# Keys times values behind the second values, and row transfers two at a time, in a linear-attention kernel

### What does this kernel compute?

```python
def _favor_phi(x, omega):
    x = x * D_HEAD ** (-0.25)
    u = jnp.einsum('bhsd,dm->bhsm', x, omega)
    nrm = 0.5 * jnp.sum(x * x, axis=-1, keepdims=True)
    phi = jnp.concatenate([jnp.exp(u - nrm), jnp.exp(-u - nrm)], axis=-1)
    return phi * M_FEAT ** (-0.5)
...
kv = jnp.einsum('bhclm,bhcld->bhcmd', Kc, Vc)
kv_pre = jnp.cumsum(kv, axis=2) - kv
...
scores = jnp.where(mask, jnp.einsum('bhcim,bhcjm->bhcij', Qc, Kc), 0.0)
num = jnp.einsum('bhcij,bhcjd->bhcid', scores, Vc) + jnp.einsum('bhcim,bhcmd->bhcid', Qc, kv_pre)
den = scores.sum(-1) + jnp.einsum('bhcim,bhcm->bhci', Qc, ks_pre)
out = num / (den[..., None] + ATT_EPS)
...
a = jnp.einsum('bsd,de->bse', a, Wo[l]) + bo[l]
h1 = _layer_norm(out + a, g1[l], be1[l])
y = jax.nn.relu(jnp.einsum('bsd,df->bsf', h1, W1[l]) + bf1[l])
y = jnp.einsum('bsf,fd->bsd', y, W2[l]) + bf2[l]
out = _layer_norm(h1 + y, g2[l], be2[l])
...
return x + _L0_attn_ref(xn, ...) + _L0_ffn_ref(xn, ...)
```

### Which lines change?

Keys times values now stand behind the second values on TensorE, and the state additions behind the second division on VectorE. All eight transfers of unit p are issued in one loop once the logits of the unit ahead are done: each as soon as its operand is there, and, for each of two groups of rows i, once the one before it has landed, so at most two at a time. The semaphores that count them are by i instead of by row of `pairs`.

```diff
--- before.py
+++ after.py
@@ -132,7 +132,7 @@
 
         names = """const_loaded q_rows_summed weights_loaded rows_summed om_ready bsq_ready vbd_set cum_set
             x_loaded0 x_loaded1 stats0 mv0 vep0 rstd0 z0_ready z0_transposed x0_dim x0_tok
-            projected operands_ready paired0 paired1 paired2 paired3 logits_ready features_ready q_masked v_projected v_stored
+            projected operands_ready paired0 paired1 logits_ready features_ready q_masked v_projected v_stored
             k_transposed ktok_stored scores_ready pw_ready kv_ready state_added state_ready
             attended den_ready rden_ready att_ready att_transposed adim_stored
             o_projected t1_ready stats1 mv1 vep1 rstd1 z1_ready z1_transposed h1_scaled h1_ready h1_dim_ready
@@ -253,25 +253,8 @@
                 ck.wait(f"back_loaded{b % 2}", b // 2, 16, 16)
                 sp.dma_start(out_v[b, :, :, :], blocks(x_tok[:, b, :])).then_inc(s["out_stored"], 16)
 
-            def set_beside(u, j):
-
-
-                for term in range(2):
-                    src = (qk, sq)[term]
-                    ck.wait("operands_ready", u, 4, 2 * j + term + 1)
-                    for i in range(NG):
-                        row = 32 * (2 * j + i) + 16 * term
-                        sp.dma_start(pairs[row:row + 16, :, :], src[HC * i:HC * (i + 1), j, :])\
-                            .then_inc(s[f"paired{2 * j + i}"], 16)
-
             load_layer(0)
             for g in steps:
-                if g.f is not None:
-
-                    ck.wait("logits_ready", g.f - 1, 4, 4)
-                    if g.a is not None:
-                        ck.wait("scores_ready", g.a, 8, 4)
-                    set_beside(g.f, 1)
                 if g.pre is not None and g.pre + 1 < NB and g.pre >= 1:
                     ck.wait("z0_ready", g.pre - 1, 1, 1)
                     load_x(g.pre + 1)
@@ -304,10 +287,19 @@
                     store_result(g.i - 3)
                 if g.p is not None:
 
+
                     ck.wait("logits_ready", g.p - 1, 4, 4)
-                    if g.a is not None:
-                        ck.wait("attended", g.a, 2, 2)
-                    set_beside(g.p, 0)
+                    for j in range(2):
+                        for term in range(2):
+                            src = (qk, sq)[term]
+                            ck.wait("operands_ready", g.p, 4, 2 * j + term + 1)
+                            for i in range(NG):
+                                row = 32 * (2 * j + i) + 16 * term
+
+                                if 2 * j + term > 0:
+                                    ck.wait(f"paired{i}", g.p, 64, 32 * j + 16 * term)
+                                sp.dma_start(pairs[row:row + 16, :, :], src[HC * i:HC * (i + 1), j, :])\
+                                    .then_inc(s[f"paired{i}"], 16)
             store_result(U - 1)
             sp.wait_ge(s["e_stored0"], 8 * NB)
             sp.wait_ge(s["e_stored1"], 8 * NB)
@@ -355,7 +347,7 @@
                 ck.wait("pw_ready", f - 1, 8, 8)
                 for row in range(4):
                     rows4 = slice(32 * row, 32 * row + 32)
-                    ck.wait(f"paired{row}", f, 32, 32)
+                    ck.wait(f"paired{row % 2}", f, 64, 32 * (row // 2) + 32)
                     for c in range(4):
                         last = mm(X[32 * c:32 * c + 32, row, :], om[rows4, f // NB, :], pairs[rows4, c, :], start=True, stop=True,
                                   tile_position=(32 * row, 32 * c))
@@ -529,10 +521,10 @@
                 if g.b is not None:
                     hidden(g.b, 0, g.pieces[0])
                     hidden(g.b, 1, g.pieces[1])
+                if g.a is not None:
+                    attend_values(g.a, 1)
                 if g.f is not None:
                     keys_values(g.f)
-                if g.a is not None:
-                    attend_values(g.a, 1)
                 if g.b is not None:
                     hidden(g.b, 2, g.pieces[2])
                     hidden(g.b, 3, g.pieces[3])
@@ -553,7 +545,7 @@
                 l = f // NB
                 ck.wait("projected", f, 2, j + 1)
                 for i in range(NG):
-                    ck.wait(f"paired{2 * j + i}", f - 1, 32, 32)
+                    ck.wait(f"paired{i}", f - 1, 64, 32 * j + 16 * term + 16)
                 from_bank = bank_of["kq"[j], f][:, :]
                 if term == 0:
                     act.activation(qk[:, j, :], from_bank, ACT.Identity, bias=vec[:, l, V_BK + j:V_BK + j + 1])\
@@ -800,10 +792,10 @@
                     dve.wait_ge(s[f"x_loaded{g.pre % 2}"], 16 * (g.pre // 2 + 1))
                     ck.wait("z0_ready", g.pre - 1, 1, 1)
                     norm_stats(xin[:, g.pre % 2, :], 0, lambda: ck.wait("stats0", g.pre, 4, 4), "stats0", "mv0")
+                if g.a is not None:
+                    divide(g.a, 1)
                 if g.f is not None:
                     add_states(g.f)
-                if g.a is not None:
-                    divide(g.a, 1)
                 if g.c is not None:
                     ck.wait("rstd2", g.c, 1, 1)
                     if g.c <= U - NB:
```

### Where does the old version spend its time?

The page is one execution under the profiler, slowest core; times in us unless marked ns, Lnnn a source line. Parts: engine busy times, 40 slices in busy tenths (PEclk is TensorE's granted clock), DMA queues, the critical chain, the costliest instruction groups (busy, mean ns, idle before and its releaser), DMA issues.

```text
span 2502.6 us, 135613 instructions
## 1 busy us (share of the span) xinstructions
PE 2209.3 (88%) x60744; PEld 1752.3 (70%) x60744; DVE 1719.8 (69%) x5549; ACT 1213.4 (48%) x2033; POOL 951.9 (38%) x1025
## 2 busy tenths in 40 slices
PE   4788899898988988999899989898989988988896
PEld 3666676676777776777777767676777776777776
DVE  2567686677777766777777667677777767666664
ACT  2444555455454545455454545454545454443542
POOL 3355654242424242434242424242424242222324
PEclk8899999999999999999999999999999999999999
DMA  6333232232323242324324223233223322324340
GB/s 108 49 55 61 50 59 44 47 72 43 57 46 54 44 75 37 63 39 60 51 49 76 43 48 52 46 54 69 50 47 52 51 48 50 71 56 76 55 79 28
DMA packets 114259, 138.35 MB, mean 55 GB/s; under 512 B 15248, under 2 KB 62992, under 8 KB 113680
## 3 DMA queue, kind: packets, MB, share of 16 engines
q1 hardware_dynamic: 113680, 129.67, 29.9%
HBM read 20.56 MB, written 8.39 MB: 12 GB/s over the span
## 4 chain that ended last, share of the span: by engine, by line
PE 80%; issue 10%; DVE 6%; POOL 3%; DMA 1%; SPq 0%; ACT 0%; POOLq 0%; DVEq 0%; ACTq 0%
PE G L338 22%; PE G L474 12%; PE B L435 9%; PE X L393 8%; PE B L424 5%; PE G L367 4%; PE X L360 4%; PE G L375 4%; PE G L459 3%; PE G L452 3%; DVE pw L677 3%; PE G L408 3%; PE G L445 1%; DVE z L669 1%; POOL x_tok L880 1%
## 5 line engine op out<-in xcount | busy, mean ns | idle before, releaser
L677 DVE TENSOR_TENSOR pw<-X,cst 128x512 f32<-128x512 f32 x768 | 476.5, 679 | 99.3 <-PE X L393 98.3
L559 ACT ACTIVATE qk<-G,vec 128x512 f32<-128x512 f32 x192 | 132.0, 687 | 784.6 <-PE G L338 779.4
L586 ACT ACTIVATE relu<-G,vec 128x512 f32<-128x512 f32 x384 | 263.8, 687 | 398.5 <-PE G L338 379.0
L338 PE MATMUL G<-h_dim,w 128*128 128x256 f32 (+1 forms) x1378 | 437.6, 465 | 0.9 <-ACT h_dim L616 0.9
L435 PE MATMUL B<-vbd,pw 128*32 128x18 f32 x24576 | 273.1, 189 | 183.8 <-issue 183.8
L880 POOL TENSOR_TENSOR x_tok<-z,r 128x512 f32<-128x512 f32 x96 | 123.6, 1287 | 765.6 <-DVE z L669 765.6
L435 PEld LDWEIGHTS B<-vbd,pw 128*32 128x32 f32 x24576 | 252.9, 113 | 192.7 <-issue 192.5
L474 PE MATMUL G<-w,relu 128*128 128x128 f32 x3072 | 384.0, 278 | 0.9 <-ACT relu L586 0.8
L474 PEld LDWEIGHTS G<-w,relu 128*128 128x128 f32 x3072 | 357.8, 192 | 17.3 <-issue 16.2
L338 PEld LDWEIGHTS G<-h_dim,w 128*128 128x128 f32 x1378 | 280.4, 217 | 70.8 <-issue 25.4
L393 PE MATMUL X<-qm,kf 32*64 32x128 f32 x12288 | 258.5, 281 | 48.1 <-issue 28.2
(11 more groups left out here) (69 smaller groups left out, 3393.3 us busy)
## 6 DMA issues: line engine op xcount, KB each, us to landing
pairs<-qk SPq DMA_DIRECT2D x384, 128.0 KB, 4.0
pairs<-sq SPq DMA_DIRECT2D x384, 128.0 KB, 4.4
xin<-in_x SPq DMA_DIRECT2D x16, 256.0 KB, 4.1
xe<-in_x SPq DMA_DIRECT2D x16, 256.0 KB, 4.9
result<-res SPq DMA_DIRECT2D x16, 256.0 KB, 4.6
xin<-result SPq DMA_DIRECT2D x16, 256.0 KB, 5.0
result<-x_tok SPq DMA_DIRECT2D x16, 256.0 KB, 5.0
w<-in_W SPq DMA_DIRECT2D x12, 256.0 KB, 5.0
```

What stands on the lines that cost most here:

```text
L338: last = mm(to[:, k * n:(k + 1) * n], coef, src[:, k * n:(k + 1) * n], start=True, stop=True)
L586: act.activation(relu[:, k, :], bank_of[("h0", "h1", "h2", "h3")[k], b][:, :], ACT.Relu, bias=vec[:, b // NB, V_BF1 + k:V_BF1 + k + 1]).th ...
L677: v.tensor_tensor(pw[:, m, row, :].rearrange("p (a t) -> p a t", a=8), X[:, row, :].rearrange("p (a t) -> p a t", a=8), cst[:, C_CAUSAL:C_ ...
```

### How long did it take before?

| what | before |
|---|---|
| time, median of 3 (lowest to highest) | 2485.48 us (2478.27 to 2496.95) |
| profiled execution: time, span | 2504.4 us, 2502.6 us |
| granted TensorE clock, mean | 0.957 |
| PE, PEld busy | 88%, 70% |
| DVE, ACT, POOL busy | 69%, 48%, 38% |
| DMA: mean, hardware_dynamic queue | 55 GB/s, 29.9% of 16 engines |
| chain that ended last | PE 80%, issue 10%, DVE 6%, POOL 3% |

### What was expected?

The prediction took TensorE to bound the kernel, with 80% of the span by the chain of waits. Its sum was 2485 + 40 - 25 + 17 = 2517 us; it predicted 2515 us, range 2450 to 2575.

### Faster or slower?

New time over old: 0.9727, so faster.

The changed kernel took 2420.66 us (median of 4, 2402.14 to 2430.42) against 2485.12 us of the kernel before beside it: ratio 0.9727, 95% interval 0.9657 to 0.9797. It is faster by 2.7%. A second set of runs gave 0.9785 (0.9739 to 0.9831).

The account below looks back on a forecast made before the run.

Parts of the forecast that it names:

- The narrow stream stays 192 products long, so the stall stays.: TensorE's narrow products: its instruction stall, 2.12 us in the unit shown, would stay, now inside the values with the keys behind.
- The prediction's way to the other side: Scores' stalls vanish, ScalarE freed, additions hidden under hidden products, stall 0.3 us shorter: 2440 us; faster by over 1%: 0.23.
- The additions come behind the stall, and the bank waits for them: +40 us.: VectorE's state additions come after the stall; TensorE's next tenant of the keys' bank waits 0.4 us a unit, about +40 us.
- The late bursts cost 25 us: Around the scores: ending the bursts of four transfers removes at most issue stalls and late rows, 28.2 and 4.3 us; say -25.
- two transfers at a time cost 17 us: In the 2.12 us stall: the instruction fetch meets a transfer, 0.2 us more on each of 85 stalls, +17 us.

### Why was the prediction wrong?

The prediction was 2515 us, slower, between 2450 and 2575; the change brought 2420.66 us against 2485.12, 2.7% faster.

**The main cause of the gain.** Before the change, TensorE stood still inside the second values (`attend_values(a, 1)`, 128 narrow products) for 183.8 us in 85 places, about 2.1 us in a typical unit, because the next 256 of its instructions were not there. They came late because the wait for the stored values (those of keys times values, 64 narrow products) stood ahead of all 192 narrow products and held the stream of instructions, though TensorE itself was still busy with wide products. With the second values first that wait comes later. The stops fell to 79.2 us. Moving the two waits of keys times values alone, in the changed kernel, back ahead of all narrow products brought the stops back to 229.0 us and the time to 1.0377 of before; leaving the old order and putting 32 instructions more ahead of it took them to 36.7 us and the time to 0.9547. The order of the work itself is worth nothing that shows: with the waits in front, the new order took 2596.75 us and the old one 2598.86 us.

How late the block comes, from the start of the values product with x_dim to the start of the block's packet, over 95 units (all but the first):

| kernel | ratio | median us | units over 3.2 us | stops in the second values, us |
|---|---|---|---|---|
| before | 1 | 3.72 | 76 | 183.8 |
| order and transfers (the change) | 0.9727 | 1.59 | 0 | 79.2 |
| the same once more | 0.9785 | 1.76 | 0 | 100.9 |
| order alone | 0.9478 | 1.97 | 0 | 52.1 |
| transfers alone | 1.0386 | 3.74 | 85 | 232.4 |
| order and transfers, waits in front | 1.0377 | 3.69 | 86 | 229.0 |
| before, 32 instructions more ahead | 0.9547 | 0.31 | 14 | 36.7 |

The two groups do not overlap: the three kernels whose blocks come late are the three slowest. Inside a group the lateness does not order the times; there the transfers count. Unit by unit the tie to the wait is close. In the 76 late units of the kernel before, the packet starts 1.02 to 1.70 us behind the end of the instruction that stores the values (median 1.12), and each of them has a stop of over 1.5 us; the other 19 have none. With the waits in front the median is 1.09 us, in 86 units, each again with such a stop. In the changed kernel the packet starts before the values are stored, by 1.0 us in the median.

The Trainium skill, page "Runtime: NRT & Kernel Launch", section "Instruction fetch mechanics", states that instructions arrive in blocks of 16 KiB, 256 of them, which the engine's sequencer fetches over a DMA queue of its own while it runs the block before. By that the traces agree: 480 packets of 16 KB in every run. The same section calls the cost of crossing a block mostly hidden. Here most of the 480 crossings show no stop, but the 85 stops in the second values took 183.8 us of 2502.6 before; the measurement decides.

**"The narrow stream stays 192 products long, so the stall stays."** This is the step that failed. The cause was named rightly (nothing releases TensorE, so it waits for its instructions), and then taken for a property of the narrow stream's length, so the sum had no term for it. It is one of the block's place against a wait: in a unit of the changed kernel the same 192 products ran from 1203.64 to 1205.66 us without a stop, and over all units the stops fell by 104.6 us (183.8 to 79.2). The prediction's way to the other side, 2440 us, let this stop shrink by 0.3 us a unit; it shrank by 1.1.

**The additions come behind the stall, and the bank waits for them: +40 us.** Right in kind, too large. The transposes did begin to wait for the state additions: 17.0 us in 56 places, at most 0.5 us each. With two other products that wait for the additions (3.0 and 2.6 us) it is 22.6 us.

**The late bursts cost 25 us, and two transfers at a time cost 17 us.** The first is confirmed in part: stops of TensorE at the scores were 28.2 us before, 4.0 us with the transfers alone and 1.7 us with the change; but with the new order alone, the bursts still there, they were 13.1 us. The second was far too small. With the old order, the transfers alone cost 3.9%, some 97 us of 2504; with the new order, 2.6 to 3.1%. What is seen of it: with the transfers alone the stops in the second values rose by 48.6 us (183.8 to 232.4) and a new stop of 26.9 us appeared inside the second products with the states; the packets of the two blocks fetched in this part of the unit took 1.40 and 1.33 us on average in the changed kernel against 1.12 and 1.11 us with the order alone (the packet fetched at the scores, where the bursts had been, went the other way, 1.10 against 1.71 us). The estimate had added 0.2 us to one stop a unit and left the clock out. With the new order most of the cost is idle time: against the profile of the order alone (2365.7 us), the two of the changed kernel (2400.3 and 2426.1) have 31.9 and 54.0 us more idle time of TensorE and only 2.7 and 6.4 us more busy time, and stops of over 1.5 us in the second values come in 28 and 38 of the 95 units in place of none. With the old order, the clock has a larger share: 61.5 us more idle and 35.5 us more busy time.

**The clock, which the prediction did not have.** The mean granted clock rose from 0.957 to 0.984. At the lower of its two levels, 1.2 GHz, TensorE spent 215.8 us before and 76.8 us after, added up from the records. Many of its falls come behind a stop. One such unit of the kernel before, stretch by stretch (us, PE busy, PEld, DVE, ACT, POOL, PEclk, DMA share, GB/s):

```profile
1263.40:1265.60 2.20, 2.20 (x101) 1.73 (x100) 1.15 (x3) 1.94 (x4) 0.00 (x0) 1.00 0.04 11
1265.70:1268.00 2.30, 0.10 (x11) 0.10 (x14) 1.33 (x7) 0.97 (x2) 0.00 (x0) 1.00 0.00 0
1268.20:1271.50 3.30, 3.30 (x91) 2.79 (x80) 2.14 (x9) 0.21 (x1) 0.07 (x1) 0.50 0.21 69
1271.80:1274.00 2.20, 2.20 (x72) 1.76 (x71) 0.76 (x8) 1.35 (x3) 2.12 (x2) 1.00 1.06 123
```

and TensorE in it:

```profile
1262.83 1.89 PE L338 MATMUL G<-h_dim,w 128*128 128x256 f32 x8
...
1267.90 1.35 PE L435 MATMUL B<-vbd,pw 128*32 128x18 f32 x98 [2.24 <-issue]
1269.18 3.18 PE L338 MATMUL G<-h_dim,w 128*128 128x256 f32 x8
```

Busy, then nothing for 2.24 us, then 0.50: eight hidden products take 3.18 us in place of 1.89. Of the 52 falls of the clock in the kernel before, 45 came between the start of a stop of over 1.5 us in the second values and 5 us behind its end, stretches that cover some 23% of the span; of the 19 in the changed kernel, 10. Sixteen falls are left with the order alone, none of them near such a stop, so the stops are not the only cause. Many a long stop was thus paid twice: with the 56.7 us of idle time went 45.6 us of busy time. That the fall follows from the stop is read from this order in time, in four kernels, not from a run that changed the clock alone.

**Still open.** In 19 of the 95 units of the kernel before, the block was not late although the wait was in front. These were units in which the packet of the block ahead had mostly landed a little sooner; whether a request is passed over when the block ahead is still under way was not tried. The profile shows when a packet starts, not when it is asked for, so why it starts 1.1 us behind the end of the wait is not shown. That the slower packets are how the transfers cost time is read from the means and was not tested by itself. The order alone was not run with 32 instructions more or fewer.

The unit was also taken for 22 to 23 us; the median from one values product to the next is 25.5 us before and 24.1 after. Nothing in the sum hangs on it.

### What carries over to other kernels?

Where an engine stands still inside a run of short instructions and nothing releases it, look at the DMA queues for its instruction packets and at what their start follows. Where a block of instructions ends, against a semaphore wait, can be worth more than the order of the work: one constant that put 32 instructions ahead gave 4.5% here, the whole change 2.7%. Test the two halves of a change apart: here one half gave 5.2%, and the other took about half of that away.

### What did the runs show of the hardware that was not expected?

A wait in the stream holds more than the next product. In the kernel with the waits in front it ended at 1200.13, before TensorE was free to start the narrow products at 1200.53, and the unit still lost 2.02 us at product 96, as the packet started only at 1201.24. All 86 late units of that kernel have such a stop.

TensorE ran dry at nearly a fixed place: behind 94 or 95 of the 192 narrow products in 61 of the 76 long stops before the change (64 of keys times values and 30 or 31 of the second values), and behind 94 to 96 in 27 of 28 after it. Before the change each of these stops ended 1.2 to 1.6 us after the packet's end (1241.07 to 1242.42 in the unit shown).

Where the transfers lie goes with which instruction packet of 16 KB is slow: at the scores 1.71 us on average with the bursts and 1.10 without, ahead of the narrow products 1.12 us with the order alone and 1.40 with the transfers two at a time. Two at a time cost 2.6 to 3.9% more time, though in the changed kernel TensorE waited for the data of a transfer in 2 places only, 7.1 us in all.
